# Issuing the x loads and the x1 and slice-weight stores from SyncE's queue instead of ScalarE's in a graph-attention and mixer kernel

**Profile.** The page is one execution under the profiler, slowest core; times in us unless marked ns, Lnnn a source line. Parts: engine busy times, 40 slices in busy tenths (PEclk is TensorE's granted clock), DMA queues, the critical chain, the costliest instruction groups (busy, mean ns, idle before and its releaser), DMA issues.

```text
span 981.7 us, 18530 instructions
## 1 busy us (share of the span) xinstructions
PE 918.7 (94%) x5945; PEld 703.6 (72%) x5945; DVE 705.0 (72%) x1439; ACT 696.3 (71%) x1155; POOL 206.9 (21%) x152
## 2 busy tenths in 40 slices
PE   2949999999999999999999999999999998779998
PEld 2935567777676777777777777776767676558998
DVE  2999536686969696878778787869696966637334
ACT  1627659888888888797878788888888886553330
POOL 0027001031213030313222231312131404300000
PEclk9959999999999999999999999999999999899999
DMA  9728969999999999999999999999999995076843
GB/s 263 277 113 315 347 256 400 406 362 403 387 409 380 410 382 410 381 405 389 403 388 387 405 385 403 389 404 382 410 380 408 384 334 164 11 248 212 255 125 109
DMA packets 128839, 326.03 MB, mean 332 GB/s; under 512 B 7816, under 2 KB 46088, under 8 KB 128800
## 3 DMA queue, kind: packets, MB, share of 16 engines
q1 hardware_dynamic: 101872, 300.76, 80.4%
q10 hardware_dynamic: 26928, 24.76, 7.4%
HBM read 301.39 MB, written 24.12 MB: 332 GB/s over the span
## 4 chain that ended last, share of the span: by engine, by line
PE 67%; DVE 19%; issue 6%; ACT 3%; ACTq 2%; POOL 1%; DMA 1%; DVEq 0%; POOLq 0%
PE acc L1065 38%; PE pair L1065 12%; PE tp L1138 9%; PE pST L1065 5%; DVE mask L1514 4%; DVE r L1749 3%; ACT adjT L932 2%; DVE lg L1751 2%; DVE r L1758 2%; PE tp L1428 1%; DVE vst L1473 1%; PE tp L1199 1%; DMA swl<-slice_weights_scratch 1%; DVE xst L1467 1%; ACTq L796 1%
## 5 line engine op out<-in xcount | busy, mean ns | idle before, releaser
L932 ACT ACTIVATE adjT<-tp 128x1024 fp32r<-128x1024 uint8 x512 | 493.4, 1034 | 90.8 <-PE acc L1065 61.7
L1065 PE MATMUL acc<-adjT,ghi 128*128 128x512 f32 x1024 | 434.6, 424 | 14.4 <-ACT adjT L932 10.5
L1065 PE MATMUL acc<-adjT,glo 128*128 128x512 f32 x1024 | 403.3, 394 | 0.0
L1514 DVE TENSOR_SCALAR mask<-adj 128x2048 uint8<-128x2048 int32 x256 | 338.0, 1330 | 62.2 <-PE tp L1138 60.3
L1065 PEld LDWEIGHTS acc<-adjT,ghi 128*128 128x128 f32 x1024 | 193.6, 189 | 77.0 <-ACT adjT L932 24.7
L1065 PEld LDWEIGHTS acc<-adjT,glo 128*128 128x128 f32 x1024 | 194.2, 190 | 35.2 <-issue 3.6
L1138 PEld LDWEIGHTS tp<-identb,mask 128*128 128x128 bf16 x2048 | 117.9, 99 | 75.2 <-issue 62.6
L1138 PE MATMUL tp<-identb,mask 128*128 128x128 bf16 x2048 | 160.2, 222 | 2.1 <-DVE flag L1604 2.1
L691 POOL TENSOR_TENSOR sw<-es,r 128x1024 f32<-128x1024 f32 x29 | 76.5, 2638 | 170.6 <-DVE r L1760 170.6
L663 POOL TENSOR_TENSOR c<-c,expo 128x8 f32<-128x8 f32 x16 | 26.2, 1637 | 269.4 <-ACT c L850 269.4
L1749 DVE TENSOR_REDUCE r<-pair 128x16 f32<-128x1024 f32 x29 | 35.4, 1219 | 51.1 <-PE pair L1065 51.1
(11 more groups left out here) (344 smaller groups left out, 969.5 us busy)
## 6 DMA issues: line engine op xcount, KB each, us to landing
adj<-in_adj_dram SPq DMA_DIRECT2D x128, 2048.0 KB, 11.1
slice_weights_scratch<-sw ACTq DMA_DIRECT2D x15, 1024.0 KB, 12.5
swl<-slice_weights_scratch SPq DMA_DIRECT2D x11, 1024.0 KB, 6.7
xs<-in_x_dram SPq DMA_DIRECT2D x16, 256.0 KB, 12.4
xin<-in_x_dram ACTq DMA_DIRECT2D x16, 256.0 KB, 14.7
x_scratch<-x ACTq DMA_DIRECT2D x16, 256.0 KB, 10.1
inT<-slice_weights_scratch SPq DMA_DIRECT2D x4, 1024.0 KB, 7.6
out_dram<-lg SPq DMA_DIRECT2D x16, 256.0 KB, 2.5
```

Source lines behind the costliest of these rows:

```text
L932: act.activation(adjT[:, n % NAT, :], tp8[m % NTP][:, n % GPM, :], ACT.Copy, bias=-FLOOR)\
L1065: return pe.matmul(out_ap, lhsT, rhs, start=start, stop=stop)
L1514: ts(mask[:, h % NMB, :, :], adjb[q % NBUF].rearrange("p (a h j) -> p a h j", a=TA, h=MPQ)[:, :, h % MPQ, :], 0, FLOOR, ALU.is_gt, ALU.add ...
```

**Old kernel.**

- median of 3 runs: 984.46 us (984.02 to 984.9)
- the profiled execution: 983.5 us
- its span, first to last instruction: 981.7 us
- PE busy (matmuls): 918.7 us, 94%
- VectorE busy: 705.0 us, 72%
- ScalarE busy: 696.3 us, 71%
- GpSimd busy: 206.9 us, 21%
- DMA, mean over the span: 332 GB/s, 326.03 MB
- share of 16 engines: SP's queue, ACT's queue: 80.4%, 7.4%

**Reference program.**

```python
h = h_in @ W_att                                   # N x 128
e = h @ a_att[:F_] + (h @ a_att[F_:]).T
att = jax.nn.softmax(jnp.where(adj > 0, e, MASK_FILL), axis=1)
h_prime = att @ h                                  # the big product, over adj
out = expmap0(jax.nn.sigmoid(logmap0(proj(jax.nn.elu(h_prime), c), c)), c)
...
x = x + gnn(layernorm(x), adj, ...)                # x1
# mixer: every row gets slice weights, the rows are summed into 64 slices per head
sw = softmax((xm @ W_slice.T + b_slice) / temp)    # N x 8 heads x 64 slices
st = einsum('bhnc,bhng->bhgc', fx, sw) / (sw.sum(2) + 1e-5)[..., None]
ot = hydra(st)                                     # small scan over the 64 slices
out = einsum('bhgc,bhng->bhnc', ot, sw) @ out_w.T + out_b
x = x + out
```

**Change tried.** SP takes over three issues of ACT inside the stream. In step s, `load_step` loads chunks 0 to 6, from step 3 on then stores `sw` of block s-3, loads chunk 7, loads `xin` for block s-1 and, from step 2 on, stores `x1` of block s-2. Steps 1 and 2 are written out ahead of the loop, which begins at 3. After the loop SP stores `sw` of block 13 (`keep_sw(NSB - 3)`), in front of the wait on the masks. ACT's three issues remain on the general path and in the tail (blocks 14 and 15).

```diff
-                with sp.Fori(1, NSB) as s:
+
+                def load_xin(e):
+                    wait_sp(s_x1, e)
+                    sp.dma_start(xin[:, :, :], x_v[e, :, :, :]).then_inc(s_xin, 16)
+
+                def keep_x1(e):
+                    wait_sp(s_x1, e + 1)
+                    sp.dma_start(x1_v[e, :, :, :], x1[:, :, :]).then_inc(s_x1o, 16)
+
+                def keep_sw(e):
+                    wait_sp(s_sw, TA * e + TA)
+                    sp.dma_start(sw_v[e, :, :, :], sw[:, :, :]).then_inc(s_swo, 16)
+
+                def load_step(s, behind):
                     for q in range(NQ):
                         load_adj(s, q)
+                        if q == NQ - 2 and behind > 2:
+                            keep_sw(s - 3)
+                    load_xin(s - 1)
+                    if behind > 1:
+                        keep_x1(s - 2)
+                load_step(1, 1)
+                load_step(2, 2)
+                with sp.Fori(3, NSB) as s:
+                    load_step(s, 3)
+                keep_sw(NSB - 3)
                 sp.wait_ge(s_mask, NM * NSB - (NQ - 6) * MPQ)
...
-                if n == 9:
+                if n == 9 and general:
                     load_x(e)
...
-            def second(e, n):
-
-                if n == 8:
+            def second(e, n, general=False):
+
+                if n == 8 and general:
                     store_x1(e)
...
                         evacuate(s, n)
-                    store_sw(s - 2)
...
-                        second(s, n)
+                        second(s, n, general=True)
```

**Forecast.** PE was taken to bound the kernel, busy 45.85 of each 46.5 us step. Steps 0 plus tail 14.3 + 0.7 = 15.0 on the profiled 983.5 gave 998.5; with 0.96 to the median, 999.5 us, range 993.5 to 1004.

**After the run.** Change in run time: +1.4%.

| | before | changed |
|---|---|---|
| median | 984.24 us (4 runs) | 997.66 us (4 runs, 996.87 to 998.39) |
| profiled execution, its span | 983.5, 981.7 | 998.39, 996.6 |

The ratio is 1.014 with an interval of 1.0126 to 1.0154: 13.4 us slower by the medians, 14.9 by the two profiled executions. The forecast was 999.5 (993.5 to 1004).

A forecast was written before the change was run, and what follows sets the result against it.

The forecast's parts named there:

- the cover: Tail: of the weights' 21.2 us later start, 9.8 us were covered until PE's first turn at 825.48, 11.4 not.
- With 0.1 for the semaphore and 0.4 for the store's issue: Tail: after ACT's old store issue at 818.68, SP starts the weights at about 819.05, 21.2 us later than before.
- 17.8 us for the loads: Tail: time from the first weight load's issue to the end of the weights' packets, taken as 815.7 in the old trace.
- 3.4 for what shares the engines: Tail: delay of the weights by other transfers, 2.0 us for the `sw` store and 1.4 for `x1` and `xin`.
- 0.7 us for the weights' own start-up: Tail: part of the `sw` store's 2.7 us of moving that lies in the weights' start-up, leaving 2.0.
- 0.7 for the clock: Behind PE's first turn: cost of PE returning at a low granted clock after some 14 us idle; bounds 0 to 2.7.
- 0.5 where turns and `logits` overlap: Behind PE's first turn: `logits` begins at W + 1.05 (W: weights landed), a shift of 14.3 us carried to the end.
- Time given back there only lengthens those waits: Steps: ACT's three issues, 1.16 us together, lie ahead of unrelated waits, so moving them gains 0.
- The slack of the adjacency: Steps: chunk 7 has 8.7 us of slack, 6.0 after the store's 2.7 us ahead of it; cost 0.
- The rival of a queue that holds behind a store: Steps: a chunk waits until the store has landed; 13 steps grow by 3.8 us each, 1049 us; chance 0.05.
- ACT paces the step: Steps: the 1.16 us come back in full, 15.1 us over 13 steps, with weights at their lower bound; 980.3 us; chance 0.03.
- The third, that the lateness is absorbed: Tail: turns could move into later PE pauses, so the time stays about 984.5 us; chance 0.04.

The follow-up runs named there:

- the wait alone: Kernel before, all issues on ACT, plus one added SP wait for block 13's `sw` in front of the wait on the masks: 997.22 us, ratio 1.0127.
- the order turned round: Changed kernel with the fifteen mixer weight loads issued ahead of the last `sw` store, inside the same branch: 979.78 us, ratio 0.9949.
- the later store on ACT: Kernel before, every issue on ACT, `sw` store moved from the step's end to n = 5 of the next step: 980.05 us, ratio 0.9963.
- ACT stores the last `sw`: Changed kernel with the store of block 13's `sw` given back to ACT, behind its stream: 979.95 us, ratio 0.9955.
- only `sw` on SP: Changed kernel with `xin` and `x1` back on ACT and block 13's `sw` stored by ACT behind its stream: 980.57 us, ratio 0.9971.

**Why the prediction was right or wrong.**

**The tail up to PE's first turn: right in mechanism, and in sum partly by luck.** SP's wait for `sw` of block 13 stood in front of the weights, the cover was PE's first turn, and the weights came late. The experiment with the wait alone and the one with the order turned round show it from both sides. The first turn was forecast 14.8 us later behind the stream (840.3 against 825.48) and came 14.80 us later by the profile.

**The luck: two terms inside that sum were off and cancelled.** "With 0.1 for the semaphore and 0.4 for the store's issue" put the first weight load at 819.05. On the old time scale (the last copy of `acc` at 822.03 instead of 818.87) it came at 823.3, 4.2 us later. What was missed is a pause of SP between its release and the first load, 4.3 us now. It could have been read in the old trace: mask 252, for which SP waited, ended at 793.15 + 1.23 = 794.38, and the first load went at 797.88, 3.5 us later. VectorE before:

```profile
793.15 1.23 DVE L1514 TENSOR_SCALAR mask<-adj 128x2048 uint8<-128x2048 int32 x1 [1.57 <-PE tp L1138]
```

The other term, 17.8 us for the loads and 3.4 for what shares the engines, 21.2 together, was 17.0 from first load to first turn, since the store had moved in the pause. Without the pause the same stretch measured 21.2, so that term was sized rightly for a case that did not arise. No run shows its part of 0.7 us for the weights' own start-up by itself. In the run with the wait alone the store went out on ACT's queue 2.75 us ahead of the first weight load, and the stretch took 19.5 us. The Trainium skill ("DMA: Bandwidth & Descriptors", section Queues, rings and completion order) has an engine take one queue row in order and share between rows; the traces agree in direction (21.2 with the store ahead on the same queue, 19.5 on the other), but the head start of the store differs too, so they don't prove it.

**From the first turn to the end: too small.** The forecast had the rest shift by 0.2 us more than the turn (0.7 for the clock, less 0.5 where turns and `logits` overlap); it was 3.26 us. The first burst did run at the low level:

```profile
836.00:840.00 4.00, 2.88 (x11) 2.69 (x12) 0.00 (x0) 1.47 (x5) 0.00 (x0) 0.50 0.82 253
...
882.00:886.00 4.00, 2.83 (x13) 2.47 (x14) 0.00 (x0) 1.20 (x2) 0.00 (x0) 0.50 0.92 286
```

By the turns of `fc` (856.53 before, 869.02 now) 0.85 us had come on top of the shift. Another 2.5 us came up to 891.38 (876.40 before), with PE at 0.50 in 882 to 886 and at a mean of 0.74 in the 6 us behind, in which the burst over `x1n_late` took 4.81 us; before the change it took 3.60, at the full clock. PE in the changed kernel, and the granted clock of the burst, now and before:

```profile
883.16 3.77 PE L1221 MATMUL tp<-identf,swl 128*128 128x128 f32 x16 [1.91 <-DMA swl<-slice_weights_scratch]
886.73 4.81 PE L1087 MATMUL pST<-mixer,x1n_late 128*128 128x512 f32 x8
...
886.00:892.00 6.00, 6.00 (x19) 3.27 (x18) 0.42 (x1) 1.40 (x3) 0.00 (x0) 0.74 0.58 183
...
872.00:877.00 5.00, 5.00 (x22) 2.73 (x22) 0.53 (x1) 1.58 (x4) 0.00 (x0) 1.00 0.90 313
```

This second part is not owed to the lateness: the burst took 4.83 us with the weights ahead of the store and 4.78 with the later store on ACT, neither of which is late, and 3.60 with the wait alone, which is. From the first turn to the end the nine profiled executions took:

| | steps of 46.45 us | steps of 46.18 us |
|---|---|---|
| weights in time | 156.0, 156.2 | 157.5 to 158.3 (four kernels) |
| weights late | 158.05 | 159.5, 159.9 |

So the lateness goes with some 1.8 us here, against the 0.2 of the forecast, and the shorter steps with another 1.3 to 2.1, which no term had. These are single executions. The 29 runs of the kernel before that stand beside the last three experiments spread from 980.11 to 986.73 us by themselves, and the ten whose mean granted clock was 0.979 have spans of 978.3 to 980.1 us, the six at 0.974 spans of 981.3 to 984.8. So the level that a burst gets may differ between runs of one kernel, of which one was profiled. Which pauses let the clock fall stays open, and so does whether the shorter steps cause it.

**The steps: forecast wrong, in sign.** The step that failed is "Time given back there only lengthens those waits". It holds for `x1` and `xin`, as the run with these two alone shows. It does not hold for `store_sw`, which was priced as 0.38 us of issue with the 1.67 us behind it as cover. These 1.67 us are no wait behind the store: they run from the end of the evacuation ahead of it (495.81 in the rows above) to the next one (497.48), so they hold ACT's wait for GpSimd (0.75 us up to the issue) and the issue itself, and 0.54 us is left. The profile names the transposes, which came last. The wait for GpSimd was not priced, nor was the copy of `acc` that stands three evacuations behind. That copy ended 0.13 us ahead of the product that needs it, too little to show as a wait in the step's list, and it was not looked for. 0.26 us by the 13 step boundaries is 3.4 of the 3.65 us. The sign "steps of 46.4 to 46.6 us" did not come.

**The slack of the adjacency: right.** The chunks take 11.2 us to land (median) against 11.1 before, and no mask waits for one. The rival of a queue that holds behind a store is out: a step is shorter with the store in SP's queue. The rival "ACT paces the step" was right in kind, for one wait, and far too large at 15 us. The third, that the lateness is absorbed, is out with PE's 14.6 us wait. That the result came within 2 us of the forecast is luck as well: a gain of 3.65 us in the stream, forecast as 0, met 3.26 us in the tail, forecast as 0.2. By the medians either alone would still have left it within the range.

**What to carry to other kernels.**

An issue that moves to another engine's queue brings its wait along: list what stands behind it there up to the end of the program, the code behind the loop too, and put the last one behind whatever is urgent. Price an issue by when its wait is released and by what stands behind it, not by its 0.4 us; here a store five groups later on its own engine gave all that the move could give. A chain can be held by a link that shows no wait: compare when a result is ready with when its user starts.

**What the runs showed of the hardware that was not expected.**

**A pause at the end of a branch.** SP's first load behind the branch came 3.5 us (before) and 4.5 us (ACT stores the last `sw`: mask done at 789.01, load at 793.47) after its release, and 4.3 us after the end of the store's issue in the changed kernel; over all seven kernels that have the loads behind the branch it was 2.9 (the wait alone) to 5.3 us (only `sw` on SP, and the later store on ACT). With the same loads inside the branch it was 0.06 us. During the pause one packet of the instruction queue q14 moves (796 to 797 before, 818 to 819 in the changed kernel), in all seven 1.6 to 1.8 us ahead of the first load. With the loads inside the branch none moves there; the pause and the packet (at 835.85) come behind the last load instead, ahead of the first `swl` load at 837.68. That it is the fetch of code is likely from this, not shown.

**The same issue took longer on SP's queue.** An `x1` store takes ACT 0.38 us to issue; on SP, right behind a chunk and `xin`, it took a median of 3.76 us. The changed kernel's issues of `x1` and of `xin`, min, median and max in ns:

```profile
L554 SPq DMA_DIRECT2D x_scratch<-x x14: 452/3764/5826, 181.0 to 782.0; - x14
...
L550 SPq DMA_DIRECT2D xin<-in_x_dram x15: 372/1641/3294, 140.9 to 781.4; - x15
```

Here it hid in SP's waits for masks. The cause wasn't tried.
